# Masks of the segment-maximum chain computed in the layer 0 edge pass and loaded in the layer 1 edge pass

### Which function is being tuned?

```python
# layer 0 (4 heads): attention over the edges of each source node
score = concat(f[src], f[dst], elem) @ aw + ab
w = exp(score - max(score))
pooled = segment_sum(w * f[dst], src) / segment_sum(w, src)
x = layernorm(x + pooled)
# layer 1 (4 heads of 64): attention over the edges of each destination node
scores = einsum("ehd,ehd->eh", Q[dst], K[src] + 0.2 * rel) / 8
seg_max = segment_max(scores, dst)
ex = exp(scores - seg_max[dst])
agg = segment_sum(ex / segment_sum(ex, dst)[dst] * V[src], dst)
msgs = where(deg > 0, agg, V)
x = layernorm(x + layernorm_affine(msgs @ Wo + bo + x))
```

### Which lines change?

Each batch's keys are now made in layer 0's edge pass, right behind the batch's ten groups (three DVE steps), turned on TensorE, and made into three masks (four DVE steps, before group 4 of the next batch) and one line of gates, places and flags (eleven DVE steps, before group 7). The sync engine (SP) stores both in DRAM at the end of its own loop turn. Layer 1's SP loads them batch by batch into two buffers. The chain there has 16 DVE steps; single steps are put between the steps of a group, and two of TensorE's visits stand at the end of a step. The semaphores of layer 0's pass that were one per slot are now single ones with running counts.

```diff
+MASKW = 3 * P + 1
 BATCH = RING // 2
-ROWS = BATCH * TPG * HEADS
+TB = BATCH * TPG
+ROWS = TB * HEADS
+LINE = (TB + 1) * HEADS
+LINEW = 2 * LINE + 2 * ROWS + HEADS + P
...
+                def keep(k):
+                    sp.wait_ge(s.k, (k + 1) * KEY_STEPS)
+                    sp.dma_start(t.mask_dram[bass.ds(k * ROWS, ROWS), :], masks[:, :]).then_inc(s.kept_out, 16)
+                    sp.dma_start(t.line_dram[bass.ds(k, 1), :], line[:, :]).then_inc(s.kept_out, 16)
                 turn(0, True)
                 with sp.Fori(1, NG // EL) as r:
                     turn(r, False)
+                    keep(r - 1)
+                keep(NG // EL - 1)
+                sp.wait_ge(s.kept_out, 32 * (NG // EL))
...
-                    dve.wait_ge(f_ready[b], r)
+                    wait_count(dve, s.f_ready, EL * r + b + 1 - EL)
...
+                def key_columns(k):
+                    n, tiles = k * KEY_STEPS, bass.ds(k * TB, TB)
+                    ts(key[:, :], t.local[:, tiles], float(P) - 0.5, None, ALU.min).then_inc(s.k, 1)
+                    dve.wait_ge(s.k, n + 1)
+                    tt(key[:, :].rearrange("p (g q) -> p g q", q=TPG), key[:, :].rearrange("p (g q) -> p g q", q=TPG),
+                       t.win_base[:, bass.ds(k * EL, EL)].unsqueeze(2).broadcast_to([P, EL, TPG]), ALU.add).then_inc(s.k, 1)
+                    dve.wait_ge(s.k, n + 2)
+                    ts(key4[:, :, :], key[:, :].unsqueeze(1).broadcast_to([P, HEADS, TB]), KEY_UNIT, None, ALU.mult).then_inc(s.k, 1)
+                def key_masks(k):
+                    n = k * KEY_STEPS
+                    dve.wait_ge(s.keys_turned, k + 1)
+                    if not isinstance(k, int) or k > 0:
+                        dve.wait_ge(s.kept_out, 32 * k)
+                    copy(key_row[:, :], ps_k[0:ROWS, 0:P]).then_inc(s.k, 1)
+                    dve.wait_ge(s.k, n + 4)
+                    tt(masks[:, 1:P], key_row[:, 0:P - 1], key_row[:, 1:P], ALU.subtract).then_inc(s.k, 1)
+                    ts(masks[:, P + 1:2 * P + 1], key_row[:, :], key_row[:, 0:1], -1.0, ALU.subtract, ALU.mult).then_inc(s.k, 1)
+                    ts(masks[:, 2 * P + 1:], key_row[:, :], key_row[:, P - 1:P], None, ALU.subtract).then_inc(s.k, 1)
+                def key_line(k):
+                    n = k * KEY_STEPS
+                    dve.wait_ge(s.ends_out, k + 1)
+                    k0, k1 = (ps_k[0:1, P + c * ROWS:P + (c + 1) * ROWS].rearrange("p (h n) -> p h n", h=HEADS) for c in range(2))
+                    copy(last_key[:, :, 1:TB + 1], k1).then_inc(s.k, 1)
+                    dve.wait_ge(s.k, n + 8)
+                    tt(whole[:, :, :], k0, last_key[:, :, 1:TB + 1], ALU.subtract).then_inc(s.k, 1)
+                    tt(joined[:, 0, :, :], last_key[:, :, 0:TB], k0, ALU.subtract).then_inc(s.k, 1)
+                    ts(place[:, :], last_key[:, 0, 0:1], 1.0 / KEY_UNIT, base_before[:, 0:1], ALU.mult, ALU.subtract).then_inc(s.k, 1)
+                    dve.wait_ge(s.k, n + 11)
+                    tt(gate[:, :, 1:TB + 1], whole[:, :, :], joined[:, 0, :, :], ALU.add).then_inc(s.k, 1)
+                    tt(gate_b[:, :, 0:TB - 1], whole[:, :, 0:TB - 1], joined[:, 0, :, 1:TB], ALU.add).then_inc(s.k, 1)
+                    copy(joined[:, 1, :, 0:TB - 1], joined[:, 0, :, 1:TB]).then_inc(s.k, 1)
+                    ts(goes_on, joined[:, 0, :, 0], 0.0, None, ALU.is_equal).then_inc(s.k, 1)
+                    ts(lane_row, t.cols[0:1, :], place[:, 0:1], None, ALU.is_equal).then_inc(s.k, 1)
+                    copy(last_key[:, :, 0], last_key[:, :, TB]).then_inc(s.k, 1)
+                    copy(base_before[:, :], t.win_base[0:1, bass.ds(k * EL + EL - 1, 1)]).then_inc(s.k, 1)
                 def body(r, last):
+                    first = isinstance(r, int) and r == 0
                     for b in range(EL):
+                        if b == 4 and not first:
+                            key_masks(r - 1)
+                        if b == 7 and not first:
+                            key_line(r - 1)
...
+                    key_columns(r)
...
+                def turn_keys(k):
+                    if not isinstance(k, int) or k > 0:
+                        pe.wait_ge(s.k, k * KEY_STEPS)
+                    pe.wait_ge(s.k, k * KEY_STEPS + 3)
+                    nc.tensor.transpose(ps_k[0:ROWS, 0:P], key4[:, :, :].rearrange("p h n -> p (h n)"), t.ident[:, :]).then_inc(s.keys_turned, 1)
+                def key_ends(k):
+                    pe.wait_ge(s.k, k * KEY_STEPS + 7)
...
+                    last.then_inc(s.ends_out, 1)
...
+                        if b == 3 and not first:
+                            turn_keys(r - 1)
+                        if b == 6 and not first:
+                            key_ends(r - 1)
...
-    CHAIN = 33
+    CHAIN = 16
...
+                    if b % BATCH == 2:
+                        k, part = 2 * r + b // BATCH, b // BATCH
+                        wait_count(sp, s.chain, CHAIN * (k - 1))
+                        sp.dma_start(masks[:, part, :], t.mask_dram[bass.ds(k * ROWS, ROWS), :]).then_inc(masks_in[part], 16)
+                        sp.dma_start(line[:, part, :], t.line_dram[bass.ds(k, 1), :]).then_inc(masks_in[part], 16)
...
+                    if chain_of(r, b, 0):
+                        k = chain_of(r, b, 0)[0]
+                        pe.wait_ge(s.chain, CHAIN * k + 1)
+                        turn(ps_c[0:ROWS, 0:P], masked[:, :, :].rearrange("p h n -> p (h n)"), t.ident[:, :]).then_inc(s.rows_turned, 1)
+                    if chain_of(r, b, 1):
+                        k = chain_of(r, b, 1)[0]
+                        pe.wait_ge(s.chain, CHAIN * k + 4)
...
+                        mm(at_start[:, :, TB:TB + 1], t.ones[0:1, 0:1], old_max[:, :].unsqueeze(2), start=True, stop=True).then_inc(s.ends_out, 1)
                 pipeline(pe, step)
...
-                def in_tiles(k, g0, slot):
...
+                    tt(masked[:, :, :], score[:, slot // BATCH, :, :], t.cap[:, bass.ds(g0 * TPG, TB)].unsqueeze(1).broadcast_to([P, HEADS, TB]),
+                       ALU.min).then_inc(s.chain, 1)
+                def max_so_far(k, g0, slot):
+                    part = slot // BATCH
+                    dve.wait_ge(masks_in[part], 16 * (k - part) + 32)
                     dve.wait_ge(s.rows_turned, k + 1)
...
+                    v.tensor_tensor_scan(fwd[:, :], masks[:, part, 0:P], ps_c[0:ROWS, 0:P], -BIG, ALU.add, ALU.max).then_inc(s.chain, 1)
+                def max_to_come(k, g0, slot):
+                    v.tensor_tensor_scan(bwd[:, ::-1], masks[:, slot // BATCH, P:0:-1], ps_c[0:ROWS, 0:P][:, ::-1],
+                                         -BIG, ALU.add, ALU.max).then_inc(s.chain, 1)
+                def max_in_tile(k, g0, slot):
+                    dve.wait_ge(s.chain, CHAIN * k + 3)
                     tt(top[:, :], fwd[:, :], bwd[:, :], ALU.max).then_inc(s.chain, 1)
-                def between_tiles(k, g0, slot):
...
+                def run_on(k, g0, slot):
                     dve.wait_ge(s.ends_out, k + 1)
...
-                def from_other_tiles(k, g0, slot):
...
+                    v.tensor_tensor_scan(run[:, 0:LINE], line[:, slot // BATCH, 0:LINE], ps_c[0:1, P:P + LINE], -BIG, ALU.add, ALU.max).then_inc(s.chain, 1)
+                def run_back(k, g0, slot):
+                    v.tensor_tensor_scan(run[:, LINE:2 * LINE][:, ::-1], line[:, slot // BATCH, LINE:2 * LINE][:, ::-1],
+                                         ps_c[0:1, P + LINE:P + 2 * LINE][:, ::-1], -BIG, ALU.add, ALU.max).then_inc(s.chain, 1)
+                def carries(k, g0, slot):
+                    dve.wait_ge(s.chain, CHAIN * k + 6)
+                    near = run[:, :].rearrange("p (c x) -> p c x", c=2)[:, :, 0:LINE].rearrange("p c (h n) -> p c h n", h=HEADS)[:, :, :, 0:TB]
+                    tt(carry[:, :, :, :], near, line[:, slot // BATCH, 2 * LINE:2 * LINE + 2 * ROWS].rearrange("p (c h n) -> p c h n", c=2, h=HEADS),
+                       ALU.add).then_inc(s.chain, 1)
+                    tt(drop[:, :], old_max[:, :], run[:, LINE:2 * LINE:TB + 1], ALU.subtract).then_inc(s.chain, 1)
+                def drops(k, g0, slot):
+                    at = 2 * LINE + 2 * ROWS
+                    dve.wait_ge(s.chain, CHAIN * k + 8)
+                    stt(down[:, :], drop[:, :], 0.0, line[:, slot // BATCH, at:at + HEADS], ALU.min, ALU.mult).then_inc(s.chain, 1)
+                    v.tensor_copy(old_max[:, :], run[:, TB:LINE:TB + 1]).then_inc(s.chain, 1)
+                def from_before(k, g0, slot):
                     dve.wait_ge(s.carried, k + 1)
...
                     v.tensor_copy(down_lane[:, :], ps_c[:, 324:324 + HEADS]).then_inc(s.chain, 1)
...
+                    stt(top[:, :], masks[:, slot // BATCH, P + 1:2 * P + 1], ps_c[0:ROWS, 320:321], top[:, :], ALU.add, ALU.max).then_inc(s.chain, 1)
+                def from_after(k, g0, slot):
+                    dve.wait_ge(s.chain, CHAIN * k + 12)
```

(112 more changed lines are left out.)

130 lines of the change are left out of this document (44 added, 86 removed).

### What does the profiler show before the change?

One profiled execution on the slowest core, in us unless ns is written; L12 is line 12 of the kernel. 1 busy time (PEld: TensorE's weight loads), 2 busy tenths in 40 slices (PEclk: granted clock), 3 DMA queues, 4 the chain that ended last, 5 costly groups with the idle time before them and its releaser, 6 DMA issues. The chain is left out here.

```text
span 2226.8 us, 48162 instructions
## 1 busy us (share of the span) xinstructions
PE 1762.7 (79%) x7858; PEld 1227.9 (55%) x7859; DVE 1667.7 (75%) x4901; ACT 1218.5 (55%) x4718; POOL 1156.6 (52%) x1660
## 2 busy tenths in 40 slices
PE   7679898788788735999696778787887878887586
PEld 5456665566566524666342556555555556555343
DVE  1996387767776737999941998888888889897367
ACT  2123487667776635999431365555565565655510
POOL 1000277777777767999301544444454454544172
PEclk8777799979898967999897798988898898988755
DMA  3024256555556616999233665655665566669211
GB/s 103 6 98 174 59 171 169 157 152 158 148 149 147 146 44 194 269 268 271 85 106 117 195 174 155 168 150 167 154 177 157 156 166 153 167 164 137 89 56 46
DMA packets 331362, 324.15 MB, mean 146 GB/s; under 512 B 96936, under 2 KB 290342, under 8 KB 331134
## 3 DMA queue, kind: packets, MB, share of 16 engines
q1 hardware_dynamic: 274942, 154.06, 28.1%
q0 software_dynamic: 56320, 169.13, 25.0%
HBM read 241.72 MB, written 87.98 MB: 148 GB/s over the span
## 5 line engine op out<-in xcount | busy, mean ns | idle before, releaser
L1118 POOL DMA_INDIRECT layer_edges_kv<-keys_and_values,layer_edges_at x440 | 420.2, 955 | 544.0 <-PE layer_edges_ps_s L1162 313.0
L674 POOL DMA_INDIRECT rows_by_src<-layer_edges_row,layer_edges_at x440 | 433.4, 985 | 226.5 <-issue 224.1
L1207 ACT ACTIVATE layer_edges_kv<-layer_edges_kv 128x64 f32<-128x64 f32 x1760 | 440.7, 336 | 0.3
L1162 PE MATMUL layer_edges_ps_s<-layer_edges_kv 128*128 128x264 f32 x880 | 284.3, 452 | 79.1 <-DVE all_acc L1287 67.7
L632 PE MATMUL layer_edges_ps_f<-all_table,layer_edges_hot 128*128 x880 | 278.6, 444 | 50.0 <-ACT layer_edges_row L659 48.5
L1138 PE MATMUL layer_edges_ps_q<-all_table,layer_edges_hot_t 128*128 x880 | 287.8, 456 | 4.6 <-issue 2.5
L1223 ACT ACTIVATE layer_edges_kv<-layer_edges_ps_h 128x256 f32<-128x256 f32 x220 | 83.1, 378 | 351.4 <-PE layer_edges_ps_h L1154 287.1
L764 PE MATMUL layer_sum_ps<-layer_sum_rhs,layer_sum_hot 128*128 128x260 f32 x880 | 220.6, 409 | 57.6 <-POOL layer_sum_rhs L732 57.6
L625 PE MATMUL layer_edges_ps_a<-all_table,layer_edges_hot 128*128 128x100 f32 x880 | 214.0, 379 | 54.0 <-DVE layer_edges_terms L562 43.0
L1162 PEld LDWEIGHTS layer_edges_ps_s<-layer_edges_kv 128*128 128x128 f32 x880 | 171.2, 216 | 130.4 <-issue 81.3
L632 PEld LDWEIGHTS layer_edges_ps_f<-all_table,layer_edges_hot 128*128 128x128 f32 x880 | 175.5, 217 | 105.9 <-issue 84.3
(11 more groups left out here) (280 smaller groups left out, 2968.2 us busy)
## 6 DMA issues: line engine op xcount, KB each, us to landing
layer_sum_rin<-rows_by_src SPq DMA_DIRECT2D x220, 264.0 KB, 3.2
layer_edges_wide<-edge_rows SPq DMA_DIRECT2D x220, 128.0 KB
layer_edges_wide<-edge_rows SPq DMA_DIRECT2D x220, 64.0 KB
rows_by_src<-prepare_neutral SPq DMA_DIRECT2D x50, 264.0 KB
rows_by_src<-layer_edges_row,layer_edges_at POOLq DMA_INDIRECT x440
layer_edges_kv<-keys_and_values,layer_edges_at POOLq DMA_INDIRECT x440, 4.0
layer_edges_wide<-edge_rows SPq DMA_DIRECT2D x220, 32.0 KB
layer_edges_edge<-edge_records SPq DMA_DIRECT2D x220, 8.0 KB
```

What stands on the lines that cost most here:

```text
L674: pool.indirect_dma_start(t.rows_dram, bass.IndirectOffsetOnAxis(ap=at[:, b, q:q + 1], axis=0), row[:, b, q, :], None, bounds_check=NROWS - 1,
L1118: pool.indirect_dma_start(kv[:, b, q, 0:KVROW], None, t.both_dram, bass.IndirectOffsetOnAxis(ap=at[:, b // BATCH, b % BATCH * TPG + q:b % ...
L1162: last = mm(ps_s[slot % 2][:, 0:SLOTW - D], kv[:, slot, q, 0:P], kv[:, slot, q, D:SLOTW], start=q == 0, stop=q == TPG - 1)
L1207: last = nc.scalar.activation(v, v, ACT.Copy, scale=kv[:, slot, q, WT + h:WT + h + 1])
```

### How long did it take before?

| what | before |
|---|---|
| time, median of 3 (range) | 2227.32 us (2225.16 to 2228.4) |
| profiled execution: its own time, its span | 2228.63 us, 2226.8 us |
| granted TensorE clock, mean | 0.851 |
| TensorE (PE) busy | 1762.7 us (79%) |
| DVE busy | 1667.7 us (75%) |
| ScalarE (ACT) busy | 1218.5 us (55%) |
| POOL busy | 1156.6 us (52%) |
| DMA moved | 324.15 MB |

### Faster or slower?

The edit cost 0.51% of the run time.

| what | before | changed |
|---|---|---|
| time, median (range) | 2227.86 us (2225.16 to 2230.78, 6 runs) | 2238.77 us (2236.57 to 2243.69, 6 runs) |
| ratio, 95% interval | | 1.0051 (1.0038 to 1.0065) |
| profiled span | 2226.8 us | 2236.3 us |
| granted TensorE clock, mean | 0.851 | 0.835 |
| PE, DVE busy | 1762.7, 1667.7 us | 1741.2, 1644.6 us |

The change moved time from one pass to the other: layer 0's pass lost 71.1 us and layer 1's gained 59.8 us. The stretches between them and behind them changed by less than 3 us each. The sum is the 9.5 us by which the span grew. These are times of single profiled executions.

What follows compares the result with a forecast made beforehand. The prediction took DVE as layer 1's nearest limit and POOL as layer 0's pace: 2227 us, less 70 in layer 1, plus 15 in layer 0, gives 2172 us, range 2132 to 2212.

Steps and rivals of the forecast that it cites:

- DVE bounds layer 1's pass: Layer 1's edge pass: DVE is the nearest limit, busy 348 of 400 us, against PE's 329.
- 17 steps less are worth 70 us there: Layer 1's chain: 17 of 33 DVE steps go, 3.3 us of path a batch; taken as 70 us.
- 73 us from the steps' durations: Layer 1: the removed DVE steps, 3.3 us of the path a batch over 22 batches, make 73 us.
- near its own limit: Layer 1: spreading steps shortens PE's waits a little, but PE, near its limit, may eat as much.
- POOL's scatters pace layer 0: Layer 0's pass: POOL paces it, one indirect DMA each 1.28 us, or 25.7 us a batch.
- DVE has room for 18 steps: Layer 0's pass: DVE is busy 69% of the time and itself held up by scatter landings.
- the steps at 4 us a batch: Layer 0: eighteen added DVE steps at about 0.22 us are 4 us a batch.
- the late loads cost 15 us (0 to 30): Layer 0: late loads and added DVE steps together cost between nothing and 30 us, taken as 15.
- DVE and ACT would idle about 2 us a batch: Layer 0: SP's loads issued after group 7 can idle DVE and ACT about 2 us a batch.
- 6 us of new time against a slack of some 5: Layer 0, a batch: added steps and late loads, together 6 us, set against a slack of some 5 us.
- The waits of 2.6 and 5 us a batch for landings: Layer 0: scatter landings hold DVE about 2.6 us and ACT 5 us a batch; ACT's was taken as slack.
- a stop of layer 0's whole pipeline for 5 us a batch: Slower case: late loads cost layer 0 110 us, PE holds layer 1's gain to 70; about 2267 us, chance 0.07.

### Why was the prediction wrong?

**The outcome.** I forecast 2172 us (2132 to 2212) and the kernel took 2238.8 us, 0.5% slower than before. The main cause is that the sync engine (SP), which also loads the index rows ten groups ahead, waits at the end of each loop turn for the masks that it is to store, and holds the next turn's loads behind that wait. That made layer 0's edge pass 71 us longer (637.4 us against 566.3), and so ate the 60 us that layer 1's pass gained. With only the store moved one turn later, so that it waits for nothing, the kernel took 2175.9 us, 2.5% faster than before.

**That DVE bounds layer 1's pass and that 17 steps less are worth 70 us there: right in kind, a little large.** The pass fell from 880.8 to 821.0 us, by 59.8 us. With the remaining steps in blocks as before, it was 832.3 us: 48.5 us come without the spreading and 11.3 us with it. I had worked out 73 us from the steps' durations. DVE's busy time in the pass did fall by 73.0 us (753.4 to 680.4 us), but its idle time grew by 13.2 us. That the busy time fits is luck in part: with the steps in blocks it fell by 61.7 us only, and the other 11.3 us came with the spreading, which the sum did not have. The idle time grew as DVE met TensorE more often. The multiply by the queries waited 22.7 us for TensorE, where it had waited 0.9 us; the add to the sums waited 25.8 us for it, up from 15.5 us; a wait of 12.5 us before a one-hot was gone. Part of this was in the prediction ("near its own limit"), with the two effects set off against each other.

**That POOL's scatters pace layer 0 and that DVE has room for 18 steps: right.** With all the steps and without the wait the pass took 570.2 us, against 566.3 us before. I had put the steps at 4 us a batch; the timeline of the changed kernel gives 3.2 us (1.66, 0.92 and 0.65, below).

**That the late loads cost 15 us (0 to 30): this is the step that failed.** The mechanism was named, SP issuing the round's loads only after group 7 (in fact just before it), but the pass grew by 71 us, and by 4 us with the store moved. I estimated that DVE and ACT would idle about 2 us a batch; the trace shows DVE idle 5.4 us and ACT 9.0 us before the late rows. From SP's release to the rows' arrival it took 8.2 us (533.7 to 541.9), while DVE wanted them 2.8 us after the release. And I set this against the slack that DVE and ACT had shown as waits for the scatter's landing.

The right account is the length of a ring, a loop of waits that closes on itself. It runs from SP's release over the load, its landing and the groups on ACT, PE and DVE back to the step that releases SP, and the extra DVE steps lie inside it and not beside it. Two runs size it. A wait alone for group 6's sum, in the kernel before, left the pass at 565.5 us; the same wait for group 7's, 2.5 us later, made it 591.0 us. With the second wait SP came round every 27.2 us (mean of twenty turns, from the first load of index rows to the next turn's), so the ring with the first wait takes about 24.7 us a batch (an estimate: 27.2 less 2.5), against the 25.7 us of 20 scatters.

The change adds to it, by its own timeline, 1.66 us for the line of gates (531.88 to 533.54) and 0.92 us for the masks (525.92 to 526.84). The key columns add 0.65 us: from the copy at a batch's end to the next group it is 1.40 us (516.78 to 518.18) instead of 0.75 (527.17 to 527.92, in the run with the wait for group 6). On SP, from the end of the step that releases it to the next load, it takes 2.7 us with the stores (533.7 to 536.4) and took 1.5 us without them (516.3 to 517.8, in the run with the wait for group 6), so 1.2 us more. That is 4.4 us. ACT read the first rows of a turn 3.9 us after their load was issued, in the mean of the held turns, and 3.6 us with the wait for group 6 alone, another 0.3 us. The sum is 24.7 + 4.4 + 0.3 = 29.4 us; in the changed kernel SP came round every 29.5 us (28.8 to 30.2). Neither part had cost much alone, the added steps (3.9 us in the pass) nor the hold (none); together they pass 25.7 us by 3.8 us in twenty turns. Those are 76 us, of which the pass paid 71; with the wait for group 7 alone the same sum gives 30 us and the pass paid 25, so the last 5 us are not accounted for.

**What the numbers on the path were worth.** The forecast set 6 us of new time against a slack of some 5. The new time in the ring was 4.4 us, or 4.7 with the later landing; the slack was wrong, since in the ring it was only 1.0 us. The waits of 2.6 and 5 us a batch for landings said how far ahead DVE and ACT were of POOL with loads that came early. Once the loads are tied to a late step, this lead can't be used, because the loads no longer run ahead. Where I gave a stop of layer 0's whole pipeline for 5 us a batch as the way to the other side, I put 110 us on it and a chance of 7%; a stop of 5.4 us on DVE did come, and cost 71 us, since POOL worked through its queue meanwhile and stood only 3.4 us of it.

**That the order matters and not the work** was shown by a run in which the two blocks of mask steps and TensorE's visits stood one group earlier: 2206.9 us, 0.9% faster than before, with the pass 29.9 us shorter. That is 1.36 us a batch, and the group passed over takes DVE 1.31 us.

On the waits as such: the Trainium skill, "DMA: Bandwidth & Descriptors", section "Anatomy of one DMA — SWDGE (gpsimd) path", says that any semaphore wait of a DMA happens on the issuing sequencer before dispatch. The section is about DMAs that GpSimd issues; this case's trace agrees for SP: the 7.3 us that SP stood between its last load and the store (526.6 to 533.9) held up loads that have nothing to do with the masks.

### What carries over to other kernels?

Before a store is put on the queue that prefetches, ask when its data are ready by the clock of the loop, and store what was made one turn earlier, so that the wait is already met; otherwise every load behind it is late. When a wait ties a prefetching engine to a consumer's late step, don't hold the new delay against the idle time seen before: add up the ring from release to release, with all that was newly put inside it, and compare it with the pace of the engine that bounds the loop. Moving work from a pass bound by one engine to a pass in which that engine has room did pay here (60 us for 4 us), but only once the store that came with it no longer held up the loads.

### What did the runs show of the hardware that was not expected?

A hold of the prefetch by some microseconds a batch can be wholly free (565.5 us against 566.3 us) though ACT waits 139 us for index rows in the pass, where it had waited 12 us. Of 2.5 us more, 1.16 us a batch are paid (25.5 us over 22 batches): with a ten-deep ring of row buffers and POOL at 1.285 us a scatter, waits of other engines say little until POOL runs dry.

TensorE's granted clock, as a mean over a stretch and so between its levels of 1.2 and 2.4 GHz, was lower where TensorE waited for the late rows: 0.83 from 400 to 500 us, where it was busy 72 us and had the waits shown, against 0.87 with 80 us before. Over layer 0's whole pass it was 0.82 with the held loads, 0.89 before and 0.87 with the store a turn later. In layer 1's pass it did not follow the busy share: 0.88 with TensorE busy 84% of the pass in the changed kernel, 0.91 with 81% when the chain stood in blocks, and 0.87 with 81% before. What set it there was not looked into.

SP's small instructions are not small in a loop: from the end of the last store (534.8 us) to the next load's issue (536.4 us) it took 1.7 us, across the branch back and the address of the next load. Inside a turn it took 0.9 us from the end of a load of index rows to the next load's issue (537.6 to 538.5 us). The Trainium skill, "Runtime: NRT & Kernel Launch", section "Instruction fetch mechanics", says that a taken branch whose target isn't in the window breaks the sequential prefetch and costs a stall. No run here tells the branch from the rest of this gap.
